# Scores straight behind three projections, a finer convolution schedule, and time mixing without the reciprocal

### Which function is being tuned?

```
# layer 0, attention: differential, 16 heads in 4 groups of keys
a1, a2 = softmax(q1 k1' * s + mask), softmax(q2 k2' * s + mask)   # q, k turned by rope
out = groupnorm((a1 - lam * a2) @ v) * (1 - LAMBDA_INIT) @ Wo
# layer 0, mixing with the context: products of pairs of the 8 channels of each
# of 16 heads, a causal convolution of them along the tokens, weighted by x
# layer 0, ffn: top 2 of 8 gated experts
# layer 1, attention: 16 heads, weights stored in a packed form and scaled
# layer 1, time mixing (wkv), for each channel, token after token:
out_t  = (aa + exp(first + k_t) * v_t) / (bb + exp(first + k_t))
aa, bb = exp(w) * aa + exp(k_t) * v_t,  exp(w) * bb + exp(k_t)     # kept in range by a running maximum pp
# layer 1, ffn: x @ W + bias + (x @ A_e) @ B_e of the top 2 of 8 experts e, by x @ router
```

### What does the change do?

1. The parts of p0_in are packed and loaded in another order: load 0 is w0 and x0 (384 KB, before 513 KB), the tables come as load 1, w1 as load 2, w2 as load 3, and the context behind it. 
2. PE: keep_clock(12) and no keep_clock(3); the causal mask product is split from the scores (pe_causal) and stands between the projections; scores(0) follow project(2), and the small lambda product follows them.
3. POOL: the pairs of the second half of the context are made in four quarters behind the first four a_scaled.
4. End of heads0: on DVE turn(3) ahead of max(7) and the last unit's factors in two halves; moments and variance of sequence 0 sooner; ACT copies all four later transposes; PE takes values, average and multiply of sequence 0 sooner among the convolutions.
5. ScalarE's function tables are loaded by hand at the start, ahead of LN_CONV0 and behind moe0.
6. attn1: o_low(k) of DVE stands behind head_low(k - 1).
7. wkv1: keep_clock(9, 4) for (5, 4) ahead of the layer norm's transposes and a new keep_clock(5, 4) behind them; kept exponents of both halves by DVE, two products gone; other orders on DVE and PE; 1/den by ACT's Ln and Exp with scale -1 (guess), and one Newton step on DVE that gives -1/den; the sum into X subtracts.
8. ffn1: the product is split in routing (136 columns: router and A) and base (256 columns, which accumulate in the same bank with the delta), and DVE's two adds of x @ W are gone.

```diff
-P0_PARTS = [("w0", 4 * P), ("x0", 2 * T), ("tables", 2 * T + 2), ("w1", 4 * P), ("w2", 4 * P), ("w3", 4 * P), ("w4", 4 * P),
+P0_PARTS = [("w0", 4 * P), ("x0", 2 * T), ("w1", 4 * P), ("tables", 2 * T + 2), ("w2", 4 * P), ("w3", 4 * P), ("w4", 4 * P),
             ("x1", 2 * T), ("w5", 2 * P)]
 P0_AT = {name: sum(n for _, n in P0_PARTS[:i]) for i, (name, _) in enumerate(P0_PARTS)}
 P0_SIZE = sum(n for _, n in P0_PARTS)
-P0_LOADS = [(0, P0_AT["w1"]), (P0_AT["w1"], P0_AT["w2"]), (P0_AT["w2"], P0_AT["w3"]), (P0_AT["w3"], P0_AT["x1"]),
-            (P0_AT["x1"], P0_SIZE)]
-W_LANDED = [0, 1, 2, 3, 3, 4]
-X1_LANDED = 4
+P0_LOADS = [(0, P0_AT["w1"]), (P0_AT["tables"], P0_AT["w2"]), (P0_AT["w1"], P0_AT["tables"]),
+            (P0_AT["w2"], P0_AT["w3"]), (P0_AT["w3"], P0_AT["x1"]), (P0_AT["x1"], P0_SIZE)]
+TABLES_LANDED = 1
+W_LANDED = [0, 2, 3, 4, 4, 5]
+X1_LANDED = 5
...
-            dve.wait_ge(landed[0], 16)
+            dve.wait_ge(landed[TABLES_LANDED], 16)
...
+    def dve_last_factors(dve, half):
+
+        u, rows = N - 1, slice(half * R // 2, (half + 1) * R // 2)
+        dve.wait_ge(exped, R * u + R // 2 * (half + 1))
+        nc.vector.reciprocal(recip[:, u % 2, rows], sums[:, u % 2, rows]).then_inc(factor_done, 1)
+        dve.wait_ge(factor_done, 2 * u + 2 * half + 1)
+        if half == 0:
+            dve.wait_ge(scaled_done, u - 1)
+        nc.vector.tensor_tensor(factor[:, u % 2, rows], recip[:, u % 2, rows],
+                                sign[:, :, :].rearrange("p k h -> p (k h)")[:, rows], ALU.mult).then_inc(factor_done, 1)
...
+    def pe_causal(pe, k):
         if k == 0:
             pe.wait_ge(env["const"], 6)
-        pe.wait_ge(p0["kz_done"], b + 1)
-        pe.wait_ge(p0["added"], b * p0["rows"] + j + 2)
-        banks = [s_all[k % 2][:, h * BANK:(h + 1) * BANK] for h in range(2)]
         for h in range(2):
             if k >= 2:
                 pe.wait_ge(exped, R * (k - 2) + R // 2 * (h + 1))
-            nc.tensor.matmul(banks[h], ident_b[:, :], causal[:, :, :].rearrange("p a s -> p (a s)"),
+            nc.tensor.matmul(banks_of(k)[h], ident_b[:, :], causal[:, :, :].rearrange("p a s -> p (a s)"),
                              start=True, stop=False)
+
+    def pe_scores(pe, k):
+        b, j = divmod(k, REP0)
+        banks = banks_of(k)
+        pe.wait_ge(p0["kz_done"], b + 1)
+        pe.wait_ge(p0["added"], b * p0["rows"] + j + 2)
...
+        c = C[:, mb, :, :].rearrange("p (h i) b -> p h i b", h=HC)[:, first:end]
+        nc.gpsimd.tensor_tensor(pairs[:, first:end, mb, :, :, :], c.unsqueeze(3).broadcast_to([P, n, HD, HD, B]),
+                                c.unsqueeze(2).broadcast_to([P, n, HD, HD, B]), ALU.mult).then_inc(paired, n)
...
-        o_low(dve, k)
         values_read(dve, k + 1)
         invert(dve, k + 1)
         turned_read(dve, k)
         head_low(dve, k - 1)
+        o_low(dve, k)
...
+        def guesses(ct):
+
+            act.wait_ge(den_done, ct + 1)
+            nc.scalar.activation(log_den[:, ct, :], den_ps[ct][:, 0:BT], ACT.Ln).then_inc(guessed, 1)
+            act.wait_ge(guessed, 2 * ct + 1)
+            nc.scalar.activation(guess[:, ct, :], log_den[:, ct, :], ACT.Exp, scale=-1.0).then_inc(guessed, 1)
...
+            dve.wait_ge(guessed, 2 * ct + 2)
+            tt(miss[:, ct, :], den_ps[ct][:, 0:BT], guess[:, ct, :], ALU.mult).then_inc(inverted, 1)
+            dve.wait_ge(inverted, 2 * ct + 1)
+            nc.vector.scalar_tensor_tensor(minus_inv[:, ct, :], miss[:, ct, :], 2.0, guess[:, ct, :],
+                                           ALU.subtract, ALU.mult).then_inc(inverted, 1)
...
         maximum(0)
+        maximum(1)
         kept_exponent(0)
-        maximum(1)
         greatest(0)
+        kept_exponent(1)
         greatest(1)
         scan_bb(0)
+        scan_bb(1)
         scan_aa(0)
-        scan_bb(1)
         scan_aa(1)
...
+        def x_by(c, out, b, low):
+            return halves(nc, out, [lambda dt: XTh[:, dt, tokens(b)], lambda dt: XTl[:, dt, tokens(b)]],
+                          [lambda dt: w_hi[:, dt, c], lambda dt: w_lo[:, dt, c]], DT, low)
+
+        def routing(b):
             pe.wait_ge(ln["hi_done"], ln["highs"](s) + b + 1)
-            halves(nc, in_ps[b][:, 0:W1], [lambda dt: XTh[:, dt, tokens(b)], lambda dt: XTl[:, dt, tokens(b)]],
-                   [lambda dt: w_hi[:, dt, :], lambda dt: w_lo[:, dt, :]], DT,
-                   lambda: pe.wait_ge(ln["lo_done"], ln["lows"](s) + b + 1)).then_inc(multiplied, 1)
+            x_by(slice(D, W1), in_ps[b][:, 0:W1 - D], b, lambda: pe.wait_ge(ln["lo_done"], ln["lows"](s) + b + 1))\
+                .then_inc(multiplied, 1)
+
+        def base(b):
+            for i, k in ((0, 0), (0, 1), (1, 0)):
+                x, w = (XTh, XTl)[i], (w_hi, w_lo)[k]
+                for dt in range(DT):
+                    nc.tensor.matmul(delta_ps[b][:, 0:D], x[:, dt, tokens(b)], w[:, dt, 0:D],
+                                     start=(i == k == dt == 0), stop=False)
...
+            routing(b)
+        base(0)
         pe.wait_ge(whi_done, 2)
+        turn(0)
+        base(1)
+        turn(1)
...
-            cv["sync_context"](sp)
             pr["load"](sp, 2)
             pr["sync_lambdas"](sp)
             pr["load"](sp, 3)
+            cv["sync_context"](sp)
             pr["load"](sp, 4)
+            pr["load"](sp, 5)
...
+            cv["pool_pairs"](pool, 0, 0, HC // 2)
+            cv["pool_pairs"](pool, 0, HC // 2, HC)
+            cv["pool_rows"](pool)
             for k in range(h0["units"] + 1):
                 h0["pool"](pool, k)
+                if 1 <= k <= 4:
+                    cv["pool_pairs"](pool, 1, (k - 1) * HC // 4, k * HC // 4)
+                if k == 5:
+                    o0["pool_gains"](pool)
...
+            nc.scalar.preload_act_table_set(EXP_LN)
...
+                if k == 7:
+                    h0["dve_turn"](dve, 3)
                 h0["dve_max"](dve, k)
                 for i in pr["items"].get(k, []):
                     pr["rotate"](dve, i)
                     pr["add"](dve, i)
                 if k == 6:
                     pr["dve_values"](dve)
+                if k == 8:
+                    h0["dve_last_factors"](dve, 1)
                 h0["dve"](dve, k)
                 if k == 7:
                     o0["dve_stats"](dve, 0)
-                if k == 9:
+                    h0["dve_last_factors"](dve, 0)
                     o0["dve_moments"](dve, 0)
-            o0["dve_variance"](dve, 0)
+                if k == 8:
+                    o0["dve_variance"](dve, 0)
...
-            keep_clock(8)
-            for i in range(pr["early"]):
-                pr["project"](pe, i)
-                keep_clock(3)
-            pr["pe_lambda"](pe)
+            keep_clock(12)
+            pr["project"](pe, 0)
+            h0["pe_causal"](pe, 0)
+            pr["project"](pe, 1)
+            h0["pe_causal"](pe, 1)
+            pr["project"](pe, 2)
             for k in range(h0["units"]):
+                if k >= 2:
+                    h0["pe_causal"](pe, k)
                 h0["pe_scores"](pe, k)
+                if k == 0:
+                    pr["pe_lambda"](pe)
...
+            h0["pe_values"](pe, 0)
             convolve(0, 2)
-            h0["pe_values"](pe, 0)
             h0["pe"](pe, 8)
-            convolve(2, 4)
+            convolve(2, 3)
+            o0["pe_average"](pe, 0)
+            convolve(3, 6)
...
-            keep_clock(5, 4)
+            keep_clock(9, 4)
             for b in range(B):
                 ln["pe"](pe, LN_ATTN1, b)
...
+            keep_clock(5, 4)
+            for ct in range(DT):
+                k1["pe_new_keys"](pe, ct)
             k1["pe_new_exponents"](pe, 0)
-            k1["pe_new_keys"](pe, 1)
+            k1["pe_out_keys"](pe, 0)
             k1["pe_new_exponents"](pe, 1)
-            k1["pe_kept_exponents"](pe)
+            k1["pe_out_exponents"](pe, 0)
+            k1["pe_out_keys"](pe, 1)
+            k1["pe_out_exponents"](pe, 1)
             for ct in range(DT):
-                k1["pe_out_keys"](pe, ct)
-                k1["pe_out_exponents"](pe, ct)
-            k1["pe_denominator"](pe, 0)
-            k1["pe_numerator"](pe, 0)
-            k1["pe_denominator"](pe, 1)
-            k1["pe_numerator"](pe, 1)
-            keep_clock(4, 3)
+                k1["pe_denominator"](pe, ct)
+            for ct in range(DT):
+                k1["pe_numerator"](pe, ct)
+            keep_clock(3, 3)
             k1["pe_turn"](pe, 0)
```

142 lines of the change are left out of this document (62 added, 80 removed).

### What does the profiler show before the change?

How to read it: one execution, slowest core, us unless ns; L and a number is a source line. 1 busy time by engine, 2 the same in 40 slices (tenths; PEclk the granted TensorE clock), 3 DMA queues, 4 the chain that set the end, 5 groups by cost and what they waited for, 6 DMA issues and landing times.

```text
span 205.7 us, 4124 instructions; the slowest of 8 cores (201.7 to 205.7 us)
## 1 busy us (share of the span) xinstructions
PE 188.9 (92%) x1356; PEld 167.5 (81%) x1356; DVE 156.7 (76%) x396; ACT 110.6 (54%) x371; POOL 111.9 (54%) x119
## 2 busy tenths in 40 slices
PE   7899999989999799999999899999999998699780
PEld 6875666567889799999989789999999997478760
DVE  0137889876587386998677999999999877578774
ACT  2218988898450654343606778778778564131020
POOL 3375567752585279549413676776776932222222
PEclk9999999999999999999999999999999999969998
DMA  5984799993000499979113879879300000000001
GB/s 135 229 237 92 181 290 339 325 296 119 3 0 2 60 349 281 345 223 349 41 44 117 259 197 253 285 261 305 129 3 0 0 6 0 0 0 3 0 0 51
DMA packets 17989, 29.87 MB, mean 145 GB/s; under 512 B 2704, under 2 KB 6960, under 8 KB 17968
## 3 DMA queue, kind: packets, MB, share of 16 engines
q1 hardware_dynamic: 17968, 29.60, 48.3%
HBM read 29.31 MB, written 0.29 MB: 144 GB/s over the span
## 4 chain that ended last, share of the span: by engine, by line
PE 75%; DVE 10%; POOL 6%; issue 3%; DMA 3%; ACT 1%; POOLq 0%; DVEq 0%
PE scores L100 20%; PE scores L89 6%; PE bank L338 6%; PE scores L494 6%; PE bank L1406 5%; PE bank L997 5%; PE scores L1896 4%; POOL ln_rstd L184 3%; PE bank L1396 3%; PE scores L1377 3%; DMA p_in<-in_p_in 3%; PE scores L486 2%; PE scores L997 2%; DVE X L156 2%; PE bank L1386 1%
## 5 line engine op out<-in xcount | busy, mean ns | idle before, releaser
L423 ACT ACTIVATE a_probs<-scores,a_negmax 128x128 f32<-128x128 f32 x64 | 22.5, 378 | 4.9 <-DVE a_negmax L430 4.9
L1171 POOL TENSOR_TENSOR a_w_lo<-a_w_full,a_w_hi 128x512 fp32r<-128x512 f32 x16 | 21.2, 1327 | 6.9 <-ACT a_w_hi L1161 6.9
L840 POOL TENSOR_TENSOR m_w_lo<-m_w_raw,m_w_hi 128x1024 fp32r<-128x1024 f32 x8 | 19.1, 2382 | 6.6 <-ACT m_w_hi L832 5.6
L403 POOL TENSOR_TENSOR a_scaled<-a_probs,a_factor 128x1024 f32<-128x1024 f32 (+1 forms) x8 | 17.0, 2123 | 9.8 <-DVE a_factor L461 9.8
L184 POOL TENSOR_TENSOR ln_rstd<-ln_var_eps,minus_half 128x1 f32<-128x1 f32 x12 | 6.5, 550 | 27.0 <-DVE ln_var_eps L144 27.0
L1243 POOL TENSOR_TENSOR a_normed<-a_probs,a_recip 128x256 f32<-128x256 f32 x16 | 11.4, 710 | 16.9 <-DVE a_recip L1304 16.8
L1896 PE MATMUL scores<-ones 128*128 128x128 f32 x126 | 18.7, 302 | 1.1 <-DVE sign L2036 1.1
L1264 ACT ACTIVATE a_probs<-scores,a_negmax 128x128 f32<-128x128 f32 x32 | 11.5, 364 | 14.0 <-DVE a_negmax L1293 14.0
L1896 PEld LDWEIGHTS scores<-ones 128*128 128x128 f32 x126 | 17.5, 216 | 1.2 <-DVE sign L2036 1.1
L881 ACT ACTIVATE m_act_g<-scores 128x256 f32<-128x256 f32 x16 | 6.2, 385 | 17.0 <-PE scores L100 13.8
L1179 POOL TENSOR_TENSOR a_wv_lo<-a_wv_full,a_wv_hi 128x256 fp32r<-128x256 f32 x16 | 14.4, 900 | 0.0
(11 more groups left out here) (250 smaller groups left out, 606.7 us busy)
## 6 DMA issues: line engine op xcount, KB each, us to landing
a_w_raw<-in_a_w SPq DMA_DIRECT2D x10, 512.0 KB, 6.2
m_w_raw<-in_m_w SPq DMA_DIRECT2D x8, 512.0 KB, 14.8
a_w_more<-in_a_w SPq DMA_DIRECT2D x6, 512.0 KB, 6.9
a_o_raw<-in_a_wo SPq DMA_DIRECT2D x10, 256.0 KB, 6.0
c_toep<-c_rows_dram SPq DMA_DIRECT2D x1, 2048.0 KB, 13.4
m_w_down<-in_m_down SPq DMA_DIRECT2D x8, 256.0 KB, 14.6
a_wv_raw<-in_a_wv SPq DMA_DIRECT2D x4, 512.0 KB, 7.0
a_wv_more<-in_a_wv SPq DMA_DIRECT2D x4, 512.0 KB, 7.6
```

The lines of the kernel that those rows point to most:

```text
L403: nc.gpsimd.tensor_tensor(scaled[:, u % 2, 0:n, :], probs[:, u % 3, 0:n, :], factor[:, u % 2, 0:n].unsqueeze(2).broadcast_to([P, n, T]), A ...
L423: nc.scalar.activation(probs[:, k % 3, r, :], s_all[k % 2][:, r * T:(r + 1) * T], ACT.Exp, bias=negmax[:, k % 2, r:r + 1], accum_out=sums[ ...
L840: nc.gpsimd.tensor_tensor(w_lo[:, e % RING, :, :], w_raw[:, e, :, :], w_hi[:, e % RING, :, :].bitcast(F32), ALU.subtract).then_inc(wlo_don ...
L1171: nc.gpsimd.tensor_tensor(w_lo[:, h % RING, :, :], w_full[:, h % 2, :, :], w_hi[:, h % RING, :, :].bitcast(F32), ALU.subtract).then_inc(wl ...
```

### How long did it take before?

| what | value |
|---|---|
| median of 3 runs | 207.58 us (207.28 to 207.65) |
| the profiled execution | 207.46 us |
| its span on the slowest core, 7 | 205.7 us |
| outside the span | 1.76 us |
| spans of the other cores | 201.7 to 204.7 us |
| PE busy on core 7 | 188.9 us (92%) |
| DVE, ACT, POOL busy | 156.7, 110.6, 111.9 us |

### Faster or slower?

Run time went down by 2.5%.

The changed kernel takes 0.9746 of the time before (95% interval 0.9724 to 0.9768), that is about 202.3 us for 207.58; its profiled execution was 202.35 us. The forecast was 199.9, in a range of 198.0 to 202.6.

A forecast was written before the change was run, and what follows sets the result against it. PE was taken as the bound, 75% of the chain on the slowest core, 7. Gains 3.35 + 0.2 + 0.2 + 1.35 + 1.95 + 0.6 = 7.65 took 205.7 to 198.05, hence 199.9 us measured; range 198.0 to 202.6.

The forecast's parts named there:

- Start: From kernel start to first scores on core 7: scores at 10.25 us, a gain of 3.35, bounds 1.5 and 3.6.
- heads0: Up to the last maximum of attention 0: POOL's four pieces of pairs fit narrowly; +0.3 us, from 0.2 to 0.65.
- The sign that I had named: In the units of heads0: DVE's add or factor stretched to about 1 us beside pairs would show the prediction wrong.
- End of attention 0: Behind the last maximum: sequence 0's work ahead of convolutions and last factors in halves give 0.5 to 0.65 us back.
- The rival of POOL holding DVE up: In heads0's units, POOL's four pieces of pairs lock out DVE's two-input operations; time 201.4 us, chance 0.10.
- attn1: o_low, 0.83 us, moved behind the reading of the values, mostly hidden before: gain 0.2 us, bounds 0 and 0.5.
- wkv1: From first scan to addition into X: 8.8 us, by 1.35 from the clock and 1.95 from less work.
- the clock's part: In wkv1: more products of ones in PE's two waits keep the engine from resting, so no clock fall; 1.35 us.
- the maximum's scan, 0.69, covers it: In wkv1: keep_clock(5) delays the new keys by up to 0.6 us, hidden behind the maximum's scan of 0.69.
- ffn1: Split product: routing of sequence 0 begins 0.5 us sooner, DVE's two base additions go, last addition 0.6 sooner.
- my 0.10 and 0.22: Two prices in us per 136-column product in ffn1: 0.10 gains 0.6, 0.22 costs 0.75; the first was taken.
- The sum of 7.65: All terms' gains on core 7, in us, taking its span from 205.7 to 198.05.

### Why the prediction came out as it did

- **Start, 3.35 forecast, 3.68 measured on core 7.** Near in size there, by two errors that partly cancel. The first projection began at 6.23, behind the ones, where I had 6.1 behind the load; and from it to the scores it was 3.63 instead of 4.15, since a projection between its neighbours takes 0.9 and not 1.1. Core 5 was to gain 2.95 and gained 2.30: PE was at its slow level through all 24 records of ones (5.49 us, forecast 4.5 to 5.4), and no landing stands in its chain: what was meant to bridge a wait had become the wait. The third weights landed at about 8.8 on core 4, which waits for them; I had 8 to 8.5 and no wait.
- **heads0, +0.3 forecast, +0.39 measured.** Right in size. The cause is the quarters, 0.36, and not the moved turn, which alone costs 0.04 here. The sign that I had named, an addition stretched to about 1 us, is there once (1.18).
- **End of attention 0, forecast a gain of 0.5 to 0.65, measured a loss of 1.08.** This is the step that failed: "the last factors in halves; that gives 0.5 to 0.65 back". Together with heads0 it was a gain of 0.2 with bounds -0.5 and +0.9, and was -1.47, outside its own bounds. I walked the lists with the durations of the old rows, and by these a factor of four columns takes 0.16. The rival of POOL holding DVE up had the right mechanism, and I had quoted its rule and its rows, but put it only beside the pairs. It acted beside a_scaled too, on two operations that the change had moved there. The factors in one piece give 1.14 back, which shows it. The other part of the step failed as well: values, average and multiplication ahead of convolutions gained nothing, 0.02 to 0.03.
- **attn1, 0.2 forecast.** The move gives 0.3; a rhythm 0.5 longer, on three cores and core 5 among them, takes it away.
- **wkv1, 3.3 forecast, 3.26 measured.** 8.86 for 8.8. The reason given for the clock's part holds by half. PE's rest fell from 1.42 to 0.54 with nine ones ahead of the transposes, and no core of 88 fell; but with five ahead, and the new order, only 1 of 8 fell where it had been 6, so something else had kept most of them up, and what it is stays open. The ones behind were not needed, and "the maximum's scan, 0.69, covers it" failed: they cost 0.35. Without them it is 8.51, so the rest of the walk was 0.3 too long, and that the two cancel in 8.8 is luck.
- **ffn1, 0.6 forecast, 0.63 measured.** The narrow product costs 0.11, between my 0.10 and 0.22 and at the good end.
- **The slowest core.** I wrote that all end below or at core 7. Core 7 came out at 199.5 (forecast 198.05: heads0 and the end of attention 0 took 1.7 more, the start 0.3 less), but core 5 lies 1.1 above it: 0.5 from the start, 0.4 from attn1 and 0.2 behind the last normalise.

The sum of 7.65 became 6.2 on core 7 and 5.1 between the slowest cores. The sign and the large terms held. The range held the time near its upper end, and that is in part luck: it was made of the bounds of all terms, and one of them alone went 1.0 past its own.

### What carries over to other kernels?

When instructions of VectorE and GpSimd change places, do not carry their durations over: list for every moved operation with two inputs in SBUF what GpSimd runs at that moment, and add that instruction's rest. Starting the other engine sooner can be the loss. Compare an edit at a point where all engines meet again, as a norm is, and not at one engine's instruction: the 0.35 of the quarters did not show at the last maximum of one kernel and was there behind it. Where the slowest of several cores counts, make the sum for each core that is within a few per cent, since a stage with two lengths takes a good part of a gain away from the maximum.

### What did the runs show of the hardware?

- A product of four columns on VectorE took 0.81 to 0.86 us instead of 0.16 beside a GpSimd product, and an addition of 128 columns 1.18 instead of 0.29.
- Products in fp32r with 136 columns took 0.11 us each, with 256 columns 0.12 and with 392 columns 0.19.
- Logarithm, exponential and a Newton step on 128x256 elements, in 0.38 + 0.42 + 0.42 + 0.43 us on two engines, beat a reciprocal of 1.76 by 0.94 for two of them, as the halves overlap.
- A core's clock fell after PE had rested 1.4 us ahead of the transposes behind attn1 (6 of 8 cores in one kernel, 1 of 8 in another) or 1.0 us ahead of those behind wkv1 (4 of 64), on some cores and not on others with the same list. It fell on none of 88 cores with a rest of 0.54 us ahead of the first, and on none of 24 with no rest to speak of ahead of the second.
